# Expert routing: order of the first loads, and normalizing by ScalarE instead of VectorE

## The edit

The normalize becomes ScalarE's: x times `rstd` plus `fall`, where `fall` = -mean times `rstd` is computed by one small VectorE operation per step (`shift`). ScalarE normalizes step i + 1 ahead of the copies of step i. SyncE issues `ident` behind the first load, then the loads of steps 1 and 2, then the other constants in two groups with semaphores of their own. The two casts of VectorE move from the start into the loop, behind the third `shift`.

```diff
@@ -723,6 +723,7 @@
         mv = m.sb("mv", [P, 2, J, 2])
         veps = m.sb("veps", [P, 2, J])
         rstd = m.sb("rstd", [P, 2, J])
+        fall = m.sb("fall", [P, 2, J])
         logits = m.sb("logits", [P, J, E_N])
         best = m.sb("best", [P, J, 8])
         best_no = m.sb("best_no", [P, J, 8], U32)
@@ -755,6 +756,8 @@
         ps_h = m.ps("hidden", [P, 2, D])
         ps_y = m.ps("result", [P, 2, D])
 
+        ident_in = m.sem("ident_in")
+        gate_in = m.sem("gate_in")
         consts_in = m.sem("consts_in")
         weights_in = m.sem("weights_in")
         sets = m.sem("sets")
@@ -766,6 +769,7 @@
         mean_done = m.sem("mean_done")
         var_done = m.sem("var_done")
         rstd_done = m.sem("rstd_done")
+        fall_done = m.sem("fall_done")
         xn_done = m.sem("xn_done")
         turned = m.sem("turned")
         xnT_done = m.sem("xnT_done")
@@ -809,13 +813,15 @@
                 sp.dma_start(x_in[:, i % RB], steps_of(xbuf)[i]).then_inc(x_loaded[i % RB], 16)
 
             load_x(0)
-            for dst, src in ((ident[:], w["ident"]), (gate[:], w["gate_wide"].rearrange("(c p) e -> p c e", p=P)), (quarters[:], w["quarters"]),
-                             (before_f[:], w["before"]), (expert_no[:], w["expert_no"]), (lane_no[:], w["lane_no"]),
-                             (tile_no[:], w["tile_no"]), (slot_f[:], w["slot_no"]), (spare_row[:], w["spare_row"]),
-                             (segment[:], w["segment"])):
-                sp.dma_start(dst, src).then_inc(consts_in, 16)
+            sp.dma_start(ident[:], w["ident"]).then_inc(ident_in, 16)
             for i in range(1, RB):
                 load_x(i)
+            for dst, src in ((gate[:], w["gate_wide"].rearrange("(c p) e -> p c e", p=P)), (quarters[:], w["quarters"]),
+                             (expert_no[:], w["expert_no"])):
+                sp.dma_start(dst, src).then_inc(gate_in, 16)
+            for dst, src in ((before_f[:], w["before"]), (lane_no[:], w["lane_no"]), (tile_no[:], w["tile_no"]),
+                             (slot_f[:], w["slot_no"]), (spare_row[:], w["spare_row"]), (segment[:], w["segment"])):
+                sp.dma_start(dst, src).then_inc(consts_in, 16)
             sp.wait_ge(sets, 3)
             for d in (xn_d, xbuf):
                 sp.dma_start(spare_of(d), zero).then_inc(cleared, 16)
@@ -888,7 +894,19 @@
                     act.wait_ge(logits_full, i - 1)
                 nc.scalar.copy(parted[:, i % 2, :], ps_h[:, i % 2, :]).then_inc(parted_done, 1)
 
+            def normalise(i):
+                act.wait_ge(fall_done, i + 1)
+                if i >= RB:
+                    act.wait_ge(xn_stored[i % RB], i // RB * 16)
+                    act.wait_ge(turned, (i - RB + 1) * J)
+                for j in range(J):
+                    nc.scalar.activation(xn[:, i % RB, j, :], x_in[:, i % RB, j, :], ACT.Identity,
+                                         bias=fall[:, i % 2, j:j + 1], scale=rstd[:, i % 2, j:j + 1]).then_inc(xn_done, 1)
+
+            normalise(0)
             for i in range(STEPS):
+                if i + 1 < STEPS:
+                    normalise(i + 1)
                 if i >= 2:
 
                     act.wait_ge(quarters_full, i - 1)
@@ -900,7 +918,7 @@
             part(STEPS - 1)
             act.wait_ge(gaps_done, STEPS)
             nc.scalar.activation(e_gap[:], gap[:], ACT.Exp).then_inc(e_done, 1)
-            act.wait_ge(consts_in, 10 * 16)
+            act.wait_ge(consts_in, 6 * 16)
             act.wait_ge(hot_done, 2 * STEPS)
             nc.scalar.activation(told[:, :, 0, :], hot[:].rearrange("p e n -> p n e"), ACT.Copy,
                                  scale=lane_no[:, 0:1]).then_inc(lane_told, 1)
@@ -944,11 +962,6 @@
 
         @block.vector
         def _(dve):
-            dve.wait_ge(consts_in, 10 * 16)
-            dve.wait_ge(sets, 2)
-            nc.vector.tensor_copy(slot_no[:], slot_f[:]).then_inc(casts, 1)
-            nc.vector.tensor_copy(before[:], before_f[:]).then_inc(casts, 1)
-
             def measure(i):
                 dve.wait_ge(x_loaded[i % RB], (i // RB + 1) * 16)
                 for j in range(J):
@@ -961,14 +974,12 @@
                     dve.wait_ge(rstd_done, i - 1)
                 nc.vector.tensor_scalar(veps[:, i % 2, :], mv[:, i % 2, :, 1], EPS, None, ALU.add).then_inc(var_done, 1)
 
-            def normalise(i):
+            def shift(i):
                 dve.wait_ge(rstd_done, i + 1)
-                if i >= RB:
-                    dve.wait_ge(xn_stored[i % RB], i // RB * 16)
-                    dve.wait_ge(turned, (i - RB + 1) * J)
-                for j in range(J):
-                    nc.vector.tensor_scalar(xn[:, i % RB, j, :], x_in[:, i % RB, j, :], mv[:, i % 2, j, 0:1],
-                                            rstd[:, i % 2, j:j + 1], ALU.subtract, ALU.mult).then_inc(xn_done, 1)
+                if i >= 2:
+                    dve.wait_ge(xn_done, (i - 1) * J)
+                nc.vector.scalar_tensor_tensor(fall[:, i % 2, :], mv[:, i % 2, :, 0], -1.0, rstd[:, i % 2, :],
+                                               ALU.mult, ALU.mult).then_inc(fall_done, 1)
 
             def choose(i):
                 dve.wait_ge(logits_full, i + 1)
@@ -997,9 +1008,14 @@
             for i in range(STEPS):
                 if i + 1 < STEPS:
                     measure(i + 1)
-                normalise(i)
+                shift(i)
                 if i >= 3:
                     choose(i - 3)
+                if i == 2:
+                    dve.wait_ge(consts_in, 6 * 16)
+                    nc.vector.tensor_copy(slot_no[:], slot_f[:]).then_inc(casts, 1)
+                    nc.vector.tensor_copy(before[:], before_f[:]).then_inc(casts, 1)
+                    dve.wait_ge(gate_in, 3 * 16)
             for i in range(STEPS - 3, STEPS):
                 choose(i)
 
@@ -1084,7 +1100,7 @@
 
         @block.tensor
         def _(pe):
-            pe.wait_ge(consts_in, 10 * 16)
+            pe.wait_ge(ident_in, 16)
 
             def turn(i):
                 for j in range(J):
@@ -1097,6 +1113,8 @@
                     done.then_inc(turned, 1)
 
             def gate_quarters(i):
+                if i == 0:
+                    pe.wait_ge(gate_in, 3 * 16)
                 if i >= 2:
                     pe.wait_ge(parted_done, i - 1)
                 pe.wait_ge(xnT_done, (i + 1) * J)
```

## The computation

```python
x = x + ffn(layernorm(x))          # eps 1e-5, no gain or bias
# ffn, T = 4096 rows, E = 12 experts, top 2, cap = 427
logits = x @ gate_w.T
rw, sel = top_k(softmax(logits), 2); rw = rw / rw.sum(-1)
# per expert: the first cap rows that chose it,
h = silu(xs @ w1.T * (xs @ w3.T)) @ w2.T   # F = 64
# weighted by rw and added into its row
```

## Where the time went without the edit

| | |
|---|---|
| time, median of 3 | 2268.34 us (2267.05 to 2272.65) |
| the profiled execution | 2268.49 us, span 2266.7 us |
| mean granted clock of TensorE | 0.907 |
| busy share of the span | PE 84%, DVE 60%, ACT 56%, POOL 13% |
| routing loop of f1 | about 1342 to 1414 us |
| routing loop of f2 | about 1962 to 2033 us |
| share of the ended-last chain in DMA f_x_in<-x | 1.0% |

### One profiled run, no edit

The page is one execution under the profiler, slowest core; times in us unless marked ns, Lnnn a source line. Parts: engine busy times, 40 slices in busy tenths (PEclk is TensorE's granted clock), DMA queues, the critical chain, the costliest instruction groups (busy, mean ns, idle before and its releaser), DMA issues. The chain is left out here.

```text
span 2266.7 us, 28703 instructions
## 1 busy us (share of the span) xinstructions
PE 1900.6 (84%) x11472; PEld 923.5 (41%) x11472; DVE 1369.0 (60%) x2081; ACT 1259.4 (56%) x1075; POOL 287.4 (13%) x257
## 2 busy tenths in 40 slices
PE   5899999998899999999989937598389999666980
PEld 4433333333333333333422215344168888543440
DVE  3387777878767677777678748522265555484220
ACT  3489899896678887887888804143122222131430
POOL 0000000000000000000000001376300000013762
PEclk9899999998999999999999977688599999877885
DMA  5000001011002111111003249377611110493877
GB/s 211 33 11 20 28 10 38 11 33 61 28 10 75 34 56 36 36 61 57 28 6 98 75 159 286 121 152 119 133 65 56 56 57 28 145 307 91 146 111 191
DMA packets 110901, 185.87 MB, mean 82 GB/s; under 512 B 10672, under 2 KB 40752, under 8 KB 110384
## 3 DMA queue, kind: packets, MB, share of 16 engines
q1 hardware_dynamic: 90800, 139.98, 18.8%
q0 software_dynamic: 19968, 44.05, 10.9%
HBM read 112.17 MB, written 80.22 MB: 85 GB/s over the span
## 5 line engine op out<-in xcount | busy, mean ns | idle before, releaser
L393 ACT ACTIVATE aa_probs<-aa_ps_scores 128x2048 f32<-128x2048 f32 (+1 forms) x320 | 518.5, 1620 | 231.8 <-PE aa_ps_scores L645 224.2
L529 DVE TENSOR_TENSOR aa_total<-aa_total,aa_probs 128x2048 f32<-128x2048 f32 (+3 forms) x256 | 488.0, 1906 | 119.0 <-ACT aa_probs L399 110.2
L399 ACT ACTIVATE aa_probs<-aa_probs 128x2048 f32<-128x2048 f32 (+1 forms) x320 | 527.5, 1649 | 0.0
L641 PE MATMUL aa_ps_scores<-aa_qk 32*128 32x512 f32 (+3 forms) x2560 | 331.8, 588 | 50.8 <-ACT aa_probs L393 50.7
L661 PE MATMUL aa_ps_context<-aa_probs,aa_v 128*32 128x512 f32 (+3 forms) x2560 | 303.1, 546 | 9.1 <-DVE aa_probs L512 8.9
L591 PE MATMUL aa_ps_shared<-aa_xnT,aa_wg 128*128 128x512 f32 x512 | 263.0, 630 | 15.0 <-DVE aa_xnT L455 12.1
L641 PEld LDWEIGHTS aa_ps_scores<-aa_qk 32*128 32x128 f32 x2560 | 102.4, 187 | 262.1 <-ACT aa_probs L393 179.1
L591 PEld LDWEIGHTS aa_ps_shared<-aa_xnT,aa_wg 128*128 128x128 f32 x512 | 86.8, 192 | 158.2 <-issue 139.4
L871 POOL DMA_INDIRECT x<-f_res,f_row_of x96 | 141.6, 1475 | 70.7 <-DMA x<-f_res,f_row_of 41.9
L596 PEld LDWEIGHTS aa_ps_shared<-aa_wg,aa_xnT 128*128 128x128 f32 x1024 | 122.1, 193 | 61.2 <-issue 57.4
L618 PE MATMUL aa_ps_shared<-aa_wo,aa_ctx_in 128*128 128x512 f32 x256 | 128.1, 623 | 12.5 <-DMA aa_ctx_in<-contexts 12.0
(11 more groups left out here) (152 smaller groups left out, 2278.0 us busy)
## 6 DMA issues: line engine op xcount, KB each, us to landing
f_x_in<-x SPq DMA_DIRECT2D x16, 1024.0 KB, 8.3
xn<-f_xn SPq DMA_DIRECT2D x16, 1024.0 KB, 6.7
aa_x_one<-in_x SPq DMA_DIRECT2D x48, 256.0 KB, 2.7
contexts<-aa_ctx_out SPq DMA_DIRECT2D x32, 256.0 KB, 2.2
aa_ctx_in<-contexts SPq DMA_DIRECT2D x32, 256.0 KB, 3.6
x<-aa_y_one SPq DMA_DIRECT2D x32, 256.0 KB, 2.5
ab_x<-x SPq DMA_DIRECT2D x16, 512.0 KB, 4.0
x<-ab_total SPq DMA_DIRECT2D x32, 256.0 KB, 2.0
```

Of the source, the lines that this page charges most:

```text
L393: nc.scalar.activation(probs[:, u % RP, :, left:], ps_s[:, :, left:], ACT.Tanh, scale=1.0 / (SQRT_HD * CAPPED)).then_inc(tanh_done, 1)
L399: nc.scalar.activation(at, at, ACT.Exp, scale=CAPPED).then_inc(exp_done, 1)
L529: nc.vector.tensor_tensor(acc[:, :, left:], before[:, :, left:], probs[:, u % RP, :, left:], ALU.add).then_inc(summed, 1)
L641: nc.tensor.matmul(ps_s[:, h, left:], qk[rows, G % 2, 1, keys], qk[rows, G % 2, 0, queries], start=True, stop=False)
```

## Timing with the edit

The edit hardly moved the run time (+0.42%).

The changed kernel takes 2278.83 us (median of 5 runs, 2275.90 to 2282.13), the kernel before, on the same chips, 2271.07 us: a ratio of 1.0042 (95% interval 1.003 to 1.0054), some 9.5 us slower (7.8 us by the two medians). The profiled execution took 2275.90 us, with a span of 2274.0 us at a mean granted clock of 0.906.

The account below looks back on a forecast made before the run. It took the loop's middle as bound by loads waiting for normalized buffers, 14 us per two steps with ScalarE. Per layer -2 start, -1.5 middle, +1.5 end make -2; twice, -4 us, giving 2264.3 us, range 2256 to 2271.

Parts of the forecast that it names:

- the sum of middle and end: Routing loops of both expert layers: -1.5 us in the middle against +1.5 us at the end, per layer.
- Measuring starts 2.5 us sooner: Start of each routing loop: loads 1 and 2 asked for about 4.5 us earlier, measuring 2.5 us sooner; -2 us per layer.
- the first store and next load leave 2 us sooner: Start of each routing loop: after the first normalize, its store and the next load leave about 2 us sooner.
- A normalize costs ScalarE the 0.59 us of a copy: Routing loop: four ScalarE operations at 0.59 us each make a normalize 2.4 us, where VectorE took 1.9.
- Middle: -1.5 us per layer: Middle of each routing loop: loads return later, at most half of the head start survives; -1.5 us per layer.
- End: +1.5 us per layer: Loop end: last normalize between ScalarE's copies of steps 5 and 6; last statistics to last choice about 18 us, not 16.
- The strongest way to the other side: Routing loops: ScalarE becomes the limit, each step 0.5 us more, 2274 us; slower was given 0.09.
- The relief of VectorE: Middle of the loop: VectorE loses 2.2 us of normalizing per step of about 6.7; given almost no worth.

## Afterwards

### Why the prediction was wrong

The main cause of the measured outcome: the normalize moved to ScalarE, whose in-order queue also holds the copies that TensorE waits for. In the tail of each routing loop (from the last statistics on) TensorE's transposes of step 6 need the copies of step 5 to be done, and these now stand behind a whole normalize, four tiles of 0.80 us where VectorE needed 0.54 each. So the transposes start 6.7 us behind the last statistics instead of 3.6, in both layers, and the tails take 22.3 and 21.5 us instead of 16.9 and 18.3. Moved alone, with all transfers as before, the normalize made the kernel 0.73% slower (0.51 to 0.96), and the transposes started at 6.7 us too. With only the last two of the eight steps given back to VectorE, they started at 3.7 us, the tails were 16.9 and 18.3 us again, and the kernel was 0.07% over the kernel before (-0.03 to 0.17), instead of 0.42%.

I forecast 2264.3 us, 4 us faster, with a range of 2256 to 2271; it is 2278.83. The step that failed is the sum of middle and end, put at nothing per layer (-1.5 and +1.5): they grew by 3.0 and 4.3 us. The steps:

- *Measuring starts 2.5 us sooner, and the first store and next load leave 2 us sooner.* Right in both layers: the first statistics start 3.4 us earlier, and the load of step 3 leaves 3.9 and 1.8 us earlier after the first issue (15.4 and 15.6 us where it was 19.3 and 17.4). What I didn't see is that in f2 the landing took it back, 10.6 us for 8.3, so that the statistics of step 3 were 0.5 us late; in f1 they were 3.4 us early. With the clearing stores moved to the end of the loop they started another 1.3 and 2.9 us sooner. I hadn't counted these stores, which the new order puts 5.8 us ahead of the load instead of 10.1. The Trainium skill, "DMA: Bandwidth & Descriptors", section "Queues, rings and completion order", says that on each DMA engine descriptors are consumed in ring order. That run agrees with it: without the clears ahead of it the load of f2 landed after 8.4 us. It doesn't tell ring order from a plain sharing of the DMA engines, which would look the same.
- *A normalize costs ScalarE the 0.59 us of a copy, 2.4 us for four.* Wrong size: 0.80, and 2.93 for four. The copy carries no scale or bias from memory. The Trainium skill, "ScalarE: Activation LUTs", section "What ACT_TABLE_LOAD costs", gives 186 ns plus 0.833 ns per element, about 93 ns more for each pointer operand, and 93 ns of overlap back to back. By that page an estimate for 512 elements and two pointers is 799 ns, and 2.92 us for four; the trace agrees.
- *Middle: -1.5 us per layer.* This step had the wrong sign, and it contradicted its own reason. I had worked out that a load can't be asked for before its buffer is normalized, so that two steps would take 14 us for 13.4, and then booked a gain. Measured from the statistics of step 3 to those of step 5, two steps took 14.8 and 14.9 us, for 13.7 and 13.3, and the middle grew by 3.0 us. It also missed a second path. In f2 the profile's chain from the statistics of step 3 to the last runs over no load: the copies wait behind a normalize on ScalarE, TensorE's transposes for the copies, a choice on VectorE for TensorE (4.7 and 3.1 us of idling), and the next statistics for the choice. How the 3.0 us divide between this path and the slower return of the loads is not shown. The middle grew in every run with ScalarE normalizing (29.0 to 30.9 us) and not in the one with the new order and VectorE (27.0 and 26.9; before 27.0 and 26.6). The middle is the smaller part of the loss, though: with the last two steps back on VectorE it was still 29.1 and 29.8 us, 5.3 more in both layers together, of which the start paid 2.3, and the whole time was 0.07% over.
- *End: +1.5 us per layer, 18 us from the last statistics instead of 16.* Right in direction, and mis-sized: 22.3 and 21.5 us instead of 16.9 and 18.3, so 4.3. I had named the order on ScalarE, but put the last normalize behind the copies of step 5 and saw only ScalarE's own line. What counts is one step earlier: the copies of step 5 stand behind the normalize of step 6, and TensorE waits for them, 3.1 us in both layers. The other 2.3 us of f1 come with a lower granted clock behind the longer idling (0.50 for 1.00 in the transposes of step 6), which I had at nothing. Turning the order round is no cure: with the copies ahead of the normalize the transposes started 2.7 us sooner, but the tail stayed at 22.2 and 22.1, as the last normalize then stood behind copies and TensorE ran at a lower clock, 0.78 in the tail.
- *The strongest way to the other side: ScalarE as the limit, 2274 us.* The sign and the rough size came, the mechanism only in part. In the middle ScalarE was busy 10.57 us of 14, and idle for 4.2 us ahead of the normalize of step 4 in both layers, so it was not the limit; it delayed TensorE by what stood where in its queue. I gave slower by over 0.3% a chance of 0.09.
- *The relief of VectorE is worth almost nothing.* Right in the outcome: it was busy 7.57 us of a window of 14 instead of 12.47, and nothing became faster by it. The sum for it was off: 6.7 less 2.2 is 4.5 us a step, not 5.3, and measured were 3.8 in that window of about two steps. No term of the forecast rests on it.

Open: of the 3.1 us by which TensorE's transposes of step 6 start later, 2.7 went when the copies were put ahead of the normalize, so most of it is the place in the queue. ScalarE's lower speed is in it too: four tiles take 2.93 us instead of 1.92, so by an estimate from these rows up to 1.0 of the 3.1 would not be there if ScalarE were as fast. The last normalize is not on the chain of the changed kernel: it ends ahead of the moment from which TensorE can use it. No run had both kinds of work on ScalarE without either wait; the one that moved the last copies to VectorE put copies and choices in one line there (tails of 22.8 and 21.2 us). No run changed TensorE's clock by itself. In the transposes of step 6 it was granted 0.50 in f1 behind 6.19 us of idling, and 1.00 before behind 2.65; in f2 it was low in both kernels, 0.56 and 0.54.

### What to carry to other kernels

Before moving work to an engine that is idle on average, write down what that engine does in the last two steps of the loop: there no later load hides anything, and the question is who waits for the work that will stand behind the new piece in the in-order queue. Here that was TensorE, through the copies that free its PSUM tiles. If a move is worth having in the middle, give the last steps back; here two steps of eight decided between 0.42% and 0.07%. And price an operation by a row of its own form: a copy without operands from memory is not an activation with scale and bias.

### What the runs showed of the hardware

- ScalarE's activation with scale and bias as per-partition operands took 797 to 839 ns on 128x512, its plain copies out of PSUM about 0.59; VectorE's subtract and multiply by two such operands 526 to 599, and its copies out of PSUM 0.68 in the median (2.48 to 2.66 us for four in a row).
- SyncE's issue of a load takes longer when much is under way: 0.5 us in the median, but 1.45 us for the load of step 3 behind the clears in f2 and 2.12 us there with the new order alone. With the clears at the end of the loop it was 0.51. The issue of the 1.5 MB of `w2`, right behind that of `w13`, held SyncE for 12.9 to 14.4 us, and the last three stores waited behind it; they are not on the chain of the tail.
- With the three loads of x asked for first and VectorE's casts moved away from the start, the first statistics began 5.3 to 5.9 us after the first issue, in all runs with that order; with the old order 8.4 to 9.2.
- TensorE's 16 transposes of 128x128 took 2.03 us at a granted clock of 1.00 and 3.64 at 0.50 (step 6 of f1, before and after).
